# A vision block with eight experts: order of the last experts' products, place of the gate parts, banks of the value units

### What does this kernel compute?

```python
h = patches @ W.T + b (with class token) + pos_embedding
h = h + attention(layernorm(h))              # 16 heads of 64, softmax over the tokens of an image
x = layernorm(h)
gates = softmax(x @ router_w + router_b)     # top 2 of 8, capacity 93 tokens an expert
buf = rows of x dispatched to their expert's slots           # (8, 93, 256)
hid = gelu(einsum('ecd,edh->ech', buf, w1) + b1[:, None, :])  # up,   256 -> 1024
out = einsum('ech,ehd->ecd', hid, w2) + b2[:, None, :]        # down, 1024 -> 256
y = sum over experts of gate * out, gathered back per token
h = h + y
```

### What does the change do?

Three things are changed. (1) The up products of the eighth expert are made in three pieces (chunks 0 to 3, 4 and 5, 6 and 7) with a bank each, for the products and for Gelu. TensorE does the first piece, then the down products of the seventh expert, then the other two pieces, then the down products of the eighth. ScalarE scales the second biases of the last two experts ahead of the eighth's Gelus, and VectorE gates the seventh expert between the split of the first piece and those of the other two. (2) The two instructions that write the gate parts on VectorE stand behind the two copies of dispatched rows. (3) The value units rotate over four banks, with a wait for the embedding's copy of each bank in place of one for three; the first query unit, which uses bank 3, waits for the eighth value unit.

```diff
@@ -228,7 +228,7 @@
             "zero_ready w_lo_ready hb_ready norm_ready x_hi_ready x_lo_ready upto_ready w2_hi_ready w2_lo0_ready w2_lo1_ready wo_lo_ready")
 
 
-        V_BANKS, QK_BANKS, LATE_QK_BANK = [0, 1, 2], [3, 4, 7], 7
+        V_BANKS, QK_BANKS, LATE_QK_BANK = [0, 1, 2, 3], [3, 4, 7], 7
         EMBED_BANKS = range(NT)
         E_BANKS = [4, 5]
         WO_BANKS = [7, 7, 0, 7, 3]
@@ -237,7 +237,10 @@
         LOGIT_COLS, COUNT_COLS = slice(0, EXPERTS), slice(EXPERTS, 2 * EXPERTS)
         XE_BANKS = [[0, 1], [2, 7]]
         GATE_BANKS = [3, 2]
-        UP_BANKS, HIDDEN_BANKS, DOWN_BANKS = [4, 7], [0, 1], [5, 6]
+
+
+        HIDDEN_PIECES = [[(0, 4), (4, 8)]] * (EXPERTS - 1) + [[(0, 4), (4, 6), (6, 8)]]
+        UP_BANKS, HIDDEN_BANKS, DOWN_BANKS = [4, 7, 3], [0, 1, 2], [5, 6]
 
         def lnT_bank(i):
             return bank[5 + i % 2 if i < NT else LNT2_BANKS[i - NT]]
@@ -622,29 +625,32 @@
                    .then_inc(b2_gated, 1)
 
             for e in range(EXPERTS):
-                for q in range(2):
-                    act.wait_ge(up_mm, 2 * e + q + 1)
+                if e == EXPERTS - 1:
+                    gate_b2(e - 1)
+                    gate_b2(e)
+                for i, (first, end) in enumerate(HIDDEN_PIECES[e]):
+                    q = first // 4
+                    act.wait_ge(up_mm, 2 * e + i + 1)
                     if e >= 1:
                         act.wait_ge(hidden_ready, 2 * (e - 1) + q + 1)
                     else:
                         act.wait_ge(xe0_ready, q + 1)
-                    for k in range(4):
-                        c = 4 * q + k
-                        act.activation(bank[HIDDEN_BANKS[q]][:, k * CAP:(k + 1) * CAP],
-                                       bank[UP_BANKS[q]][:, k * CAP:(k + 1) * CAP], ACT.Gelu, bias=b1_sb[:, e, c:c + 1]).then_inc(gelu_ready, 1)
+                    for c in range(first, end):
+                        k = c - first
+                        act.activation(bank[HIDDEN_BANKS[i]][:, k * CAP:(k + 1) * CAP],
+                                       bank[UP_BANKS[i]][:, k * CAP:(k + 1) * CAP], ACT.Gelu, bias=b1_sb[:, e, c:c + 1]).then_inc(gelu_ready, 1)
                 if e == 1:
                     for half in range(2):
                         act.wait_ge(gate_mm, half + 1)
                         act.activation(gate_rows[:, 4 * half:4 * half + 4, :],
                                        bank[GATE_BANKS[half]][0:PARTS, 0:HALF_SLOTS].rearrange("p (e c) -> p e c", e=4),
                                        ACT.Copy).then_inc(gate_rows_ready, 1)
-                if e >= 2:
+                if 2 <= e < EXPERTS - 1:
                     gate_b2(e - 1)
                 if e + 1 < EXPERTS:
                     high_w2(e + 1)
                 if e == 1:
                     gate_b2(0)
-            gate_b2(EXPERTS - 1)
 
         @block.vector
         def _(dve):
@@ -706,7 +712,7 @@
             for u, (t, half) in enumerate(V_ORDER):
                 n = TILES[t][1]
                 dve.wait_ge(v_mm, u + 1)
-                dve.tensor_tensor(v_rows[0:n, t, half * 512:(half + 1) * 512], bank[V_BANKS[u % 3]][0:n, :],
+                dve.tensor_tensor(v_rows[0:n, t, half * 512:(half + 1) * 512], bank[V_BANKS[u % 4]][0:n, :],
                                   bv_sb[0:n, half * 512:(half + 1) * 512], ALU.add).then_inc(v_ready, 1)
                 if u == 1:
                     lnT_low(NT - 1)
@@ -905,17 +911,18 @@
             dve.wait_ge(gate_inv_ready, 1)
             dve.tensor_tensor(gates[:, :, :], gate_exp[:, :, :],
                               gate_inv[:, :].unsqueeze(2).to_broadcast([128, NT, EXPERTS]), ALU.mult).then_inc(gates_ready, 1)
+
+            for half in range(2):
+                dve.wait_ge(dispatch_mm, 2 * NT - 1 + half)
+                dve.tensor_copy(xe_sb[:, 1, 4 * half:4 * half + 4, :],
+                                bank[XE_BANKS[1][half]][:, 0:HALF_SLOTS].rearrange("p (e c) -> p e c", e=4))\
+                   .then_inc(xe1_ready, 1)
+
             dve.wait_ge(gates_ready, 1)
             dve.tensor_copy(gate_parts[:, :, 0:EXPERTS], gates[:, :, :]).then_inc(gate_hi_ready, 1)
             dve.wait_ge(gate_hi_ready, 1)
             dve.tensor_tensor(gate_parts[:, :, EXPERTS:2 * EXPERTS], gates[:, :, :],
                               gate_parts[:, :, 0:EXPERTS].bitcast(f32), ALU.subtract).then_inc(gate_lo_ready, 1)
-
-            for half in range(2):
-                dve.wait_ge(dispatch_mm, 2 * NT - 1 + half)
-                dve.tensor_copy(xe_sb[:, 1, 4 * half:4 * half + 4, :],
-                                bank[XE_BANKS[1][half]][:, 0:HALF_SLOTS].rearrange("p (e c) -> p e c", e=4))\
-                   .then_inc(xe1_ready, 1)
 
             def slot_gates():
                 dve.wait_ge(gate_T, 1)
@@ -938,15 +945,16 @@
                 dve.wait_ge(row_blank_ready, 1)
                 dve.tensor_copy(row_at[0:CAP, :], row_found[:, :]).then_inc(row_at_ready, 1)
 
-            def split_hidden(e):
-                for q in range(2):
-                    cs = slice(q * HC // 2, (q + 1) * HC // 2)
-                    dve.wait_ge(gelu_ready, 8 * e + 4 * (q + 1))
+            def split_hidden(e, pieces=(0, 1)):
+                for i in pieces:
+                    first, end = HIDDEN_PIECES[e][i]
+                    cs = slice(first, end)
+                    dve.wait_ge(gelu_ready, 8 * e + end)
                     if e >= 2:
                         dve.wait_ge(down_mm, e - 1)
-                    hidden = bank[HIDDEN_BANKS[q]][:, 0:4 * CAP].rearrange("p (k c) -> p k c", k=4)
+                    hidden = bank[HIDDEN_BANKS[i]][:, 0:(end - first) * CAP].rearrange("p (k c) -> p k c", k=end - first)
                     dve.tensor_copy(hidden_hi[:, e % 2, cs, :], hidden).then_inc(hidden_hi_ready, 1)
-                    dve.wait_ge(hidden_hi_ready, 2 * e + q + 1)
+                    dve.wait_ge(hidden_hi_ready, 2 * e + i + 1)
                     dve.tensor_tensor(hidden_lo[:, e % 2, cs, :], hidden, hidden_hi[:, e % 2, cs, :].bitcast(f32),
                                       ALU.subtract).then_inc(hidden_ready, 1)
 
@@ -963,11 +971,13 @@
                .then_inc(row_blank_ready, 1)
             for e in range(EXPERTS):
                 if e + 1 < EXPERTS:
-                    split_hidden(e + 1)
+                    split_hidden(e + 1, (0, 1) if e + 2 < EXPERTS else (0,))
                 if e == 0:
                     low_w2(1)
                     slot_gates()
                     dve.wait_ge(y_blank, 1)
+                if e == EXPERTS - 1:
+                    split_hidden(e, (1, 2))
                 dve.wait_ge(down_mm, e + 1)
                 dve.wait_ge(b2_gated, e + 1)
                 if e >= 2:
@@ -1036,12 +1046,14 @@
                 cols = slice(half * 512, (half + 1) * 512)
                 if t < 2:
                     pe.wait_ge(w_lo_ready, (half + 1) * V_PIECES // 2)
-                if u >= 3:
-                    pe.wait_ge(v_ready, u - 2)
+                if u < 4:
+                    pe.wait_ge(h_ready, u + 1)
+                else:
+                    pe.wait_ge(v_ready, u - 3)
                 for c in range(DC):
                     parts = ((lnT_hi, w_hi[:, 2, c, cols]), (lnT_hi, wv_lo[:, c, cols]), (lnT_lo, w_hi[:, 2, c, cols]))
                     for k, (x, w) in enumerate(parts):
-                        last = mm(bank[V_BANKS[u % 3]][0:n, :], x[:, c, s:s + n], w,
+                        last = mm(bank[V_BANKS[u % 4]][0:n, :], x[:, c, s:s + n], w,
                                   start=c == 0 and k == 0, stop=c == DC - 1 and k == 2)
                 last.then_inc(v_mm, 1)
 
@@ -1051,6 +1063,8 @@
                 pair, which, half = QK_UNITS[u]
                 if u < EARLY:
                     dst = bank[QK_BANKS[u % 3]][:, 0:HALF]
+                    if u == 0:
+                        pe.wait_ge(v_ready, 8)
                     if u >= 3:
                         pe.wait_ge(qk0_ready, u - 2)
                 else:
@@ -1090,7 +1104,6 @@
                 embed(t)
                 add_rows(t)
                 transpose_ln(t - SPLIT)
-            pe.wait_ge(h_ready, len(V_BANKS))
             project_v(0)
             project_v(1)
             transpose_ln(NT - 2)
@@ -1308,22 +1321,24 @@
             dispatch(3, (1,))
             dispatch(4)
 
-            def up(e):
+            def up(e, pieces=(0, 1)):
                 pe.wait_ge(expert_in[e], 32)
                 if e % 4 == 0:
                     pe.wait_ge(xe0_ready, e // 4 + 1)
                     pe.wait_ge(xe1_ready, e // 4 + 1)
-                for q in range(2):
+                for i in pieces:
+                    first, end = HIDDEN_PIECES[e][i]
+                    q = first // 4
                     if e >= 1:
                         pe.wait_ge(gelu_ready, 8 * (e - 1) + 4 * (q + 1))
                     elif q == 0:
                         pe.wait_ge(slot_ready, NT)
```

(17 more changed lines are left out.)

### What does the profiler show before the change?

One profiled execution on the slowest core, in us unless ns is written; L12 is line 12 of the kernel. 1 busy time (PEld: TensorE's weight loads), 2 busy tenths in 40 slices (PEclk: granted clock), 3 DMA queues, 4 the chain that ended last, 5 costly groups with the idle time before them and its releaser, 6 DMA issues.

```text
span 182.3 us, 4150 instructions
## 1 busy us (share of the span) xinstructions
PE 172.9 (95%) x1525; PEld 157.6 (86%) x1525; DVE 119.6 (66%) x280; ACT 109.9 (60%) x379; POOL 86.3 (47%) x81
## 2 busy tenths in 40 slices
PE   7999999999999999999999999989999999999960
PEld 2799877999988888887989899879899999999960
DVE  0856674891358777789856789889648665665620
ACT  3166793365586766668949343785855865766600
POOL 1058979695032333346541054204508458298633
PEclk9999999999999999999999999999999999999998
DMA  5999956746700000029310069999039999222212
GB/s 161 376 410 412 368 158 168 187 93 210 252 4 0 0 4 0 5 36 390 101 75 36 0 185 296 353 384 302 2 66 387 268 311 374 49 22 25 22 22 22
DMA packets 17601, 29.78 MB, mean 163 GB/s; under 512 B 1730, under 2 KB 13186, under 8 KB 17489
## 3 DMA queue, kind: packets, MB, share of 16 engines
q1 hardware_dynamic: 16270, 27.82, 46.2%
q0 software_dynamic: 896, 0.79, 3.5%
q10 hardware_dynamic: 416, 0.92, 1.5%
HBM read 25.70 MB, written 1.39 MB: 149 GB/s over the span
## 4 chain that ended last, share of the span: by engine, by line
PE 68%; DVE 10%; ACT 9%; DMA 5%; issue 3%; SPq 1%; POOLq 1%; POOL 1%; DVEq 0%; ACTq 0%
PE bank L1326 16%; PE bank L1070 12%; PE bank L1342 11%; PE bank L1172 8%; ACT e_sb L532 6%; PE bank L1044 5%; PE bank L1152 4%; DMA patches_sb<-patches 4%; PE bank L1135 3%; PE bank L1211 3%; PE bank L1123 2%; DMA out<-y_sb,row_at 2%; DVE ln_sb L670 1%; DVE neg_max L726 1%; DVE eT_sb L736 1%
## 5 line engine op out<-in xcount | busy, mean ns | idle before, releaser
L532 ACT ACTIVATE e_sb<-bank,neg_max 111x111 f32<-111x111 f32 (+1 forms) x96 | 31.7, 360 | 12.5 <-DVE neg_max L726 12.5
L385 POOL TENSOR_TENSOR e_sb<-e_sb,row_inv 111x444 f32<-111x444 f32 (+1 forms) x24 | 20.1, 844 | 34.9 <-DVE row_inv L745 34.9
L1326 PE MATMUL bank<-xe_sb,w 128*128 128x93 f32 x256 | 29.7, 275 | 0.4 <-DVE xe_sb L916 0.4
L1326 PEld LDWEIGHTS bank<-xe_sb,w 128*128 128x128 f32 x256 | 29.1, 192 | 0.8 <-issue 0.7
L417 POOL TENSOR_TENSOR w_lo<-w,w_hi 128x1024 fp32r<-128x1024 f32 x8 | 21.6, 2702 | 9.8 <-ACT w_hi L595 9.8
L427 POOL DMA_INDIRECT out<-y_sb,row_at x8 | 12.9, 1606 | 20.9 <-DMA out<-y_sb,row_at 11.2
L595 ACT ACTIVATE w_hi<-w 128x1024 fp32r<-128x1024 f32 x16 | 16.1, 1051 | 9.9 <-PE bank L1342 9.9
L532 ACT ACTIVATION_READ_ACCUMULATOR e_sb<-bank,neg_max 111x1 f32 (+1 forms) x96 | 21.4, 223 | 0.0
L1070 PE MATMUL bank<-lnT_hi,w_hi 128*128 128x296 f32 x64 | 20.7, 324 | 0.2 <-DVE kT_sb L759 0.2
L633 ACT ACTIVATE bank<-bank,b_sb 128x93 f32<-128x93 f32 x64 | 15.8, 316 | 6.1 <-PE bank L1326 6.1
L1070 PE MATMUL bank<-lnT_hi,wqk_lo 128*128 128x296 f32 x64 | 19.1, 299 | 0.0
(11 more groups left out here) (153 smaller groups left out, 433.9 us busy)
## 6 DMA issues: line engine op xcount, KB each, us to landing
w<-w SPq DMA_DIRECT2D x16, 1024.0 KB, 7.4
patches_sb<-patches SPq DMA_DIRECT2D x3, 384.0 KB, 6.6
w_raw<-wv SPq DMA_DIRECT2D x1, 1024.0 KB, 9.3
w_raw<-wq SPq DMA_DIRECT2D x1, 1024.0 KB, 12.0
w_raw<-wk SPq DMA_DIRECT2D x1, 1024.0 KB, 15.1
wo_sb<-wo SPq DMA_DIRECT2D x1, 1024.0 KB, 17.5
wT_sb<-wT ACTq DMA_DIRECT2D x2, 384.0 KB, 5.0
patches_sb<-patches SPq DMA_DIRECT2D x4, 192.0 KB, 5.5
```

Of the source, the lines that this page charges most:

```text
L385: pool.tensor_tensor(e, e, row_inv[0:n, g % 2, b, :].unsqueeze(2).to_broadcast([n, 4, n]), ALU.mult).then_inc(norm_ready, 1)
L532: act.activation(e_sb[0:n, g % 2, b, j, 0:n], score_bank(g, b)[0:n, j * W3:j * W3 + n], ACT.Exp, bias=neg_max[0:n, g % 2, b, j:j + 1], acc ...
L1326: last = mm(bank[UP_BANKS[q]][:, k * CAP:(k + 1) * CAP], w1_sb[e][:, c, hc * 128:(hc + 1) * 128], xe_sb[:, c, e, :], start=c == 0, stop=c ...
```

### What were the times without the change?

| what | value |
|---|---|
| time, median of 3 runs | 184.14 us (183.93 to 184.62) |
| profiled execution | 184.11 us, span 182.3 us |
| TensorE (PE) busy | 172.9 us, 95% |
| VectorE (DVE), ScalarE (ACT), GpSimd (POOL) busy | 66%, 60%, 47% |
| granted TensorE clock, mean | 0.997 |
| down products of an expert (24 matmuls) / up products (32 instructions) | 2.85 / 3.54 us |
| Gelu of half an expert on ScalarE (4 instructions) | 1.00 us |
| one of the two steps of a split of half an expert on VectorE | 0.55 us |
| scaling of two second biases on ScalarE, from 171.45 | 0.91 us |
| a scatter, from its issue to its landing | median 3.7 us |

### Faster or slower?

The edit saved 1.2% of the run time.

The changed kernel took 181.9 us (median of 4 runs, 181.78 to 182.38), beside 184.34 us (183.93 to 184.62) for the kernel before in the same comparison: ratio 0.9877, interval 0.9859 to 0.9895, that is 2.3 us less (1.9 to 2.6). The profiled execution took 182.38 us, the slowest of the four, with a span of 180.5 us.

What follows compares the result with a forecast made beforehand. The prediction took TensorE to bound the kernel almost everywhere (busy 95% of the span) except the tail. Its terms, 1.25 us at the tail + 0.6 upstream = 1.85 us saved, gave 182.3 us, range 181.7 to 183.1.

Steps and rivals of the forecast that it cites:

- The chain does not pass through the eighth's down products.: At the tail: chain runs from eighth's up products (3.54 us) through seventh's down products (2.86) to its scatter, landing 3.38 later.
- The tail gives about 1.25 us, where both limits meet.: Last two experts: last scatter permitted at about 177.05 by the seventh's landing, 177.0 by TensorE's side; gain about 1.25 us.
- The landing side: At the tail: seventh's gated sum ready at 172.6 instead of 173.9, scatter landing about 1.3 us earlier, permitting the last at 177.05.
- the other limit: At the tail, TensorE's side: unchanged in length, eighth's sum ready at 176.71 plus 0.27 us of issue, 177.0.
- The small pieces are split well before the down products reach them.: Eighth expert at the tail: its small pieces are split well before its down products reach them; no size given.
- 0.3 us for a value bank, 0.4 us for the copy of dispatched rows, of which 0.6 arrive.: Upstream: TensorE's waits for a value bank (0.3 us) and VectorE's copy of dispatched rows (0.4) go; 0.6 of 0.7 counted.
- Part of the value gain may be taken back at waits in attention.: In attention, after the value projection: waits may take back part of the value gain, so 0.6 of 0.7 us was counted.

### Why was the prediction right, and which terms were off?

The prediction was 182.3 us (181.7 to 183.1), from 1.25 us at the tail and 0.6 us upstream (in the value projection and ahead of the experts); measured were 181.9 us, 2.3 us less than before by the ratio. The main cause of the gain is the order of the last two experts: with that order alone the kernel took 182.81 us in place of 184.09, ratio 0.9926. It works because the last scatter, which must wait until the seventh expert's scatter has landed, was held by that landing (the moment at which its transfer is reported complete) and not by TensorE. With the seventh's scatter left out of the kernel before, and nothing else moved, the time was 182.79 us, the same gain. Single executions reach the value projection up to 0.8 us apart. So gains are also read as a distance in the traces, from the transposes ahead of the fourth value unit (the fourth group of products of the value projection, at about 23 us) to the start of the last scatter: 155.61 us before, 153.46 after.

1. **"The chain does not pass through the eighth's down products."** Right, and the step that everything hangs on. The page of the profile says that TensorE is busy 95% of the span and nearly invites the conclusion that an order of equal work can't matter. But the seventh's gated sum, its scatter (3.38 us to the landing) and the last scatter made a serial path. VectorE's last sum ended at 176.71 and could have released the last scatter 0.27 us later, at 176.98; the landing let it start only at 178.31, 1.3 us after that. In the changed kernel the last scatter is released by that sum, at 176.54.

2. **"The tail gives about 1.25 us, where both limits meet."** Right in size: with the order changed alone the distance fell by 1.32 us. The landing side gained more than forecast: VectorE's split of the eighth's first piece held the seventh's gated sum for 0.2 us, not for 0.5. The forecast allowed 3.03 us from the end of ScalarE's weight conversion to that sum (169.07 to 172.1); it took 2.74 (168.64 to 171.38). On ScalarE the two biases (0.90) and four Gelus (0.96) started about 0.1 us before the row of the instruction ahead of them ended, and VectorE's sum, at 171.38, likewise starts 0.08 us before the split's row ends at 171.46; those overlaps make up nearly all of the difference. The earlier landing gained nothing more, since the other limit now holds: landing at 175.52, plus the 0.77 us that the kernel before needed from landing to start, gives 176.29, and VectorE's sum released the scatter at 176.54. With the seventh's scatter left out of the changed kernel the distance stayed at 153.43 us against 153.46: the landing no longer counts.

3. **"The small pieces are split well before the down products reach them."** Right. TensorE shows no wait there. With the second half in one piece it showed an idle time of 0.83 us in the middle of the eighth's down products, the distance grew by 1.06 us, and the kernel took 183.13 us beside 183.93 before: most of the 1.32 us that the order gives is lost again without the pieces.

4. **"0.3 us for a value bank, 0.4 us for the copy of dispatched rows, of which 0.6 arrive."** This term was under-sized. The two together, with the tail in its old order, gave 0.85 us of distance and 183.36 us beside 184.09, ratio 0.9957. The value bank gave 0.50 us, not 0.3: the distance between the starts on either side of the wait fell from 0.64 to 0.14 us. The listed idle time begins at the end of the transposes, but the following product starts 0.14 us after them when nothing holds it (0.09 to 0.14 in the four traces with four banks), before their 0.30 us are over; this wait therefore cost the idle time and the overlap that was lost. The copies of dispatched rows gave 0.30 us, less than the 0.4 forecast. In the kernel before, VectorE's first copy started 0.30 us behind ScalarE's, which needs the same dispatch products; now both start together, at 120.96. The copy itself still precedes the first up product, which starts 0.80 us after the copy does (0.79 before).

5. **"Part of the value gain may be taken back at waits in attention."** Wrong; the forecast set aside 0.1 us for it. From the fourth value unit to the last dispatch product the kernel took 98.10 us before and 98.06 after. TensorE's two listed waits in that stretch are 0.5 and 0.2 us in both, so neither grew when TensorE came earlier.

In sum 1.32 + 0.50 + 0.30 = 2.12 us, beside 2.15 us of distance between the two traces and 2.3 (1.9 to 2.6) by the times. The forecast of 1.85 was 0.27 short of that: 0.20 at the value bank, 0.10 for a loss in attention that did not come and 0.07 at the tail, less 0.10 at the copies.

The Trainium skill, "DMA: Bandwidth & Descriptors", section "Anatomy of one DMA — SWDGE (gpsimd) path", puts a fixed cost of about 2.0 us on a DMA of this path, most of it until the write is confirmed. The trace agrees in part: GpSimd's row of the seventh's scatter ends at 172.13 + 1.41 = 173.54, and it lands at 175.52, 1.98 us later, for 96 rows of 1 KB; the row's own 1.41 us come on top. It is the measured 3.4 us from start to landing that makes two scatters in series at the end worth an order of their own.

### What carries over to other kernels?

When the last steps are a chain of dependent transfers, look for the one before last: a scatter that must wait for an earlier landing puts the earlier result on the critical path, and it pays to finish that result first even if the busiest engine does exactly the same work. The next consumer then needs its inputs in smaller pieces, or the reordering opens a new wait (here it cost about 1.0 us of the 1.3 gained). To size the removal of a wait of a pipelined engine, take the distance between the starts on either side of it, with and without the wait, not the idle time alone.

### What did the runs show that was not expected?

Executions of instructions that no kernel here changes differ early on. The ten warm-up matmuls took 3.64 us in the profile of the kernel before and 4.45 us in that of the changed kernel, as TensorE's timeline of each shows (start us, us, and the wait for zeros):

```profile
1.19 3.64 PE L1077 MATMUL bank<-zeros_bf 128*128 128x512 bf16 x10 [1.19 <-DVE zeros_bf L680]
```

```profile
1.19 4.45 PE L1091 MATMUL bank<-zeros_bf 128*128 128x512 bf16 x10 [1.19 <-DVE zeros_bf L686]
```

The granted clock of both stretches reads 1.00, but the starts of the single products show a step. In the kernel before, the warm-up products start 0.43 us apart up to 3.72 us, then 0.22. In the changed kernel all ten are 0.43 apart, and the embedding's first products, of half the columns, too; from 6.57 us on these start 0.22 apart. Every one of the seven profiles has one such step, between 3.7 and 7.1 us, and before it TensorE is busy with products without a pause from 1.19 us on. The step is a factor of two, the ratio of TensorE's two clock levels (2.4 and 1.2 GHz); that it is the clock is likely but not shown, since the granted clock has no trace of it. It does fit the late start: with the step at 3.7 to 4.0 us the transposes ahead of the fourth value unit are reached at 22.70, with the step at 6.3 to 6.6 at 23.08, and with the latest, at 6.7 to 7.1 in the kernel before without the seventh's scatter, at 23.44.

The waits that the change moves ahead of the first value unit leave no mark: that unit starts 0.14 to 0.29 us after the transposes before it in the three profiles with the old waits, and 0.14 to 0.17 in the four with the new. The transposes ahead of the fourth value unit were reached between 22.66 and 23.44 us in the seven profiles, while the stretch from that unit to the last dispatch product agreed within 0.06 us (98.04 to 98.10). So differences of under a microsecond between two single executions are best read from a common place behind the start: by their spans the two profiles differ by 1.8 us, by the distance 2.15.
